# Attention values one step later in the order of scores, in a fused layer kernel

### What does this kernel compute?

```python
# a mixture-of-experts block, then attention, a scan and a routed FFN; the change lies in attention
B, N, C = x.shape                      # 2, 1024, 256; H = 16 heads of D = 16
q = _rms_norm(q)
k = _rms_norm(k)
attn = jnp.einsum('bhnd,bhmd->bhnm', q, k) * scale
attn = jax.nn.softmax(attn, axis=-1)
y = jnp.einsum('bhnm,bhmd->bhnd', attn, v)
vnorm = jnp.linalg.norm(v, axis=-1, keepdims=True)
Vn = v / jnp.maximum(vnorm, NORM_EPS)
y = y - jnp.sum(y * Vn, axis=-1, keepdims=True) * Vn
```

### Which lines change?

It moves the values of every group later against the scores: sets 0 to 12 stand behind units 6, 8, ... 30, and the last three behind 31, 33 and 35, that is behind units 1 and 3 of the next group for the last two. The two transposes of the output move from units 3 and 4 to 4 and 5. In group 0 the sets stand behind 7, 8, 10, 12 and so on, where they stood behind 7, 8, 9, 10, 12.

```diff
-VALUES_AFTER = [5, 6] + [2 * v + 4 for v in range(2, LT + LT)]
-FIRST_VALUES_AFTER = [7, 8, 9, 10] + [2 * v + 4 for v in range(4, LT + LT)]
-TURN_AFTER = [3, 4]
+VALUES_AFTER = [2 * v + 6 for v in range(13)] + [31, 33, 35]
+FIRST_VALUES_AFTER = [7, 8] + VALUES_AFTER[2:]
+TURN_AFTER = [4, 5]
```

### Where does the old version spend its time?

One profiled execution on the slowest core, in us unless ns is written; L12 is line 12 of the kernel. 1 busy time (PEld: TensorE's weight loads), 2 busy tenths in 40 slices (PEclk: granted clock), 3 DMA queues, 4 the chain that ended last, 5 costly groups with the idle time before them and its releaser, 6 DMA issues.

```text
span 829.1 us, 13128 instructions
## 1 busy us (share of the span) xinstructions
PE 791.7 (95%) x4452; PEld 519.2 (63%) x4452; DVE 468.9 (57%) x865; ACT 523.0 (63%) x696; POOL 248.3 (30%) x308
## 2 busy tenths in 40 slices
PE   8999999998999999999999999999799799999994
PEld 5778888887777877233333233234646488888884
DVE  3887666468866660652321122021466489999994
ACT  4432222463232236999999999996454288888883
POOL 5343444224433410500000001000000356777762
PEclk9999999999999999999999999999999899999999
DMA  9131111100233504055462353100197921111000
GB/s 255 19 71 59 43 35 49 51 23 29 78 126 127 102 17 60 1 77 142 88 128 38 40 77 55 23 1 1 52 326 248 377 79 51 52 49 51 25 11 1
DMA packets 52682, 64.99 MB, mean 78 GB/s; under 512 B 15889, under 2 KB 43929, under 8 KB 52636
## 3 DMA queue, kind: packets, MB, share of 16 engines
q1 hardware_dynamic: 44564, 55.96, 26.9%
q0 software_dynamic: 3312, 6.31, 2.5%
q10 hardware_dynamic: 4760, 2.12, 0.9%
HBM read 51.52 MB, written 15.60 MB: 81 GB/s over the span
## 4 chain that ended last, share of the span: by engine, by line
PE 80%; DVE 9%; ACT 4%; issue 3%; DMA 2%; ACTq 1%; DVEq 1%; POOLq 0%
PE psum L1608 43%; PE psum L1713 15%; PE psum L1700 12%; PE psum L1950 2%; PE psum L1850 2%; DVE w_lo L1481 2%; DVE hl L1037 1%; PE psum L1799 1%; PE psum L1864 1%; DVE hh L1186 1%; PE psum L1671 1%; ACT w_hi L978 1%; DVE ssum L1226 1%; DMA time_bias<-in_L_cond_time_b 1%; DMA xs<-x_d,token_s 1%
## 5 line engine op out<-in xcount | busy, mean ns | idle before, releaser
L824 ACT ACTIVATE pexp<-psum 128x1024 f32<-128x1024 f32 x256 | 238.6, 1151 | 7.6 <-PE psum L1700 7.4
L811 ACT ACTIVATE hid<-psum,b_col 128x512 f32<-128x512 f32 x96 | 66.0, 688 | 160.8 <-PE psum L1608 105.5
L1713 PE MATMUL psum<-pexp,v_ones 128*32 128x512 f32 x1024 | 136.4, 605 | 0.7 <-ACT pexp L824 0.7
L1700 PEld LDWEIGHTS psum<-q_stack,k_stack 48*128 48x128 f32 x512 | 45.6, 183 | 127.0 <-ACT pexp L824 109.3
L1700 PE MATMUL psum<-q_stack,k_stack 48*128 48x512 f32 x512 | 111.5, 480 | 2.9 <-DVE parts L1295 2.9
L1186 DVE TENSOR_SCALAR hh<-hid,scale_col 128x341 fp32r<-128x341 f32 x192 | 71.5, 414 | 69.5 <-ACT hid L811 52.9
L1037 DVE SCALAR_TENSOR_TENSOR hl<-hid,scale_col,hh 128x341 fp32r<-128x341 f32 x192 | 95.4, 538 | 3.4
L1302 DVE COPY yT<-psum 128x512 f32<-128x512 f32 x16 | 11.1, 691 | 131.3 <-PE psum L1713 131.3
L1608 PE MATMUL psum<-hh,w2h 128*128 128x512 f32 x192 | 76.6, 399 | 4.0 <-DVE hl L1037 3.7
L1608 PE MATMUL psum<-x_hi,w1h 128*128 128x512 f32 x192 | 77.0, 401 | 0.6 <-DVE x_lo L1051 0.5
L1608 PE MATMUL psum<-hh,w2l 128*128 128x512 f32 x192 | 75.0, 391 | 0.0
(11 more groups left out here) (281 smaller groups left out, 1457.9 us busy)
## 6 DMA issues: line engine op xcount, KB each, us to landing
w_all<-in_L_ffn_W SPq DMA_DIRECT2D x16, 1024.0 KB, 13.0
raw<-in_L_cond_ew SPq DMA_DIRECT2D x32, 256.0 KB, 3.1
parts_d<-parts SPq DMA_DIRECT2D x8, 1024.0 KB, 4.1
q_stack<-parts_d SPq DMA_DIRECT2D x48, 128.0 KB, 4.6
k_stack<-parts_d SPq DMA_DIRECT2D x48, 128.0 KB, 7.3
raw<-in_L_cond_sw SPq DMA_DIRECT2D x16, 256.0 KB, 3.6
x_d<-x_tm SPq DMA_DIRECT2D x2, 1024.0 KB, 5.0
x_d<-x_tm ACTq DMA_DIRECT2D x4, 512.0 KB, 3.6
```

Of the source, the lines that this page charges most:

```text
L811: act.activation(hid[k % 4][:], bank(k % 4), ACT.Gelu_apprx_tanh, bias=b1_col[:, bass.ds(4 * q + k // 2, 1)]).then_inc(gelu_done, 1)
L824: act.activation(pexp[mt % 2][:, 2 * j:2 * j + 2, 512 * h:512 * h + 512], psum[:, 2 * r:2 * r + 2, :], ACT.Exp, scale=D ** -0.5)\
L1700: ins = pe.matmul(psum[:, 2 * r + lane, :], k_stack[i][rows, j, mt * P:(mt + 1) * P], q_stack[i][rows, j, 512 * h:512 * h + 512], start=Tr ...
L1713: ins = pe.matmul(psum[VW * j:VW * j + VW, 6 + h, :], v_ones[i][:, mt, j, :], pexp[mt % 2][:, j, 512 * h:512 * h + 512], start=(mt == 0), ...
```

### How fast was the old version?

| what | value |
|---|---|
| time, median of 3 runs | 831.3 us (831.15 to 832.24) |
| profiled execution, its own time | 830.84 us |
| span of the profiled execution | 829.1 us |
| TensorE (PE) busy | 791.7 us, 95% of the span |
| ScalarE (ACT) busy | 523.0 us, 63% |
| VectorE (DVE) busy | 468.9 us, 57% |
| exponentials, L824, 256 of them | 238.6 us busy |
| scores, L1700, matmuls | 111.5 us busy |
| values, L1713, matmuls | 136.4 us busy |
| granted TensorE clock | 0.99 of full speed |

### What was expected?

The prediction took ScalarE's exponentials to pace attention, stopping where TensorE's scores come late. Its terms, 5 x 0.37 + 0.79 - 0.2 = 2.4 us, taken from 831.3 us gave 828.9 us, range 827.8 to 830.4 us.

### Faster or slower?

New time over old: 0.997, so close to no change.

The new order takes 828.98 us (median of 16 runs) against 831.38 us for the kernel before (16 runs): ratio 0.997, 95% interval 0.9956 to 0.9983, or 1.4 to 3.7 us less.

What follows compares the result with a forecast made beforehand.

Steps and rivals of the forecast that it cites:

- the gain at five of the seven changes: Group changes except those after groups 1 and 2: the stop shrinks from 0.40 to about 0.03 us, 0.37 us gained each.
- two waits of 0.185 us: TensorE ahead of a group change: it waits 0.185 us per ordinary pair of units; filling two pairs' waits gives 0.37 us.
- the idle time as the price of a stop: ScalarE at group changes: the marked idle counted as the stop, 0.40 us before and about 0.03 us after.
- The pace of 0.9225 us: ScalarE in attention: 32 exponentials of one group back to back in 29.52 us, 0.9225 us a unit.
- the changes after groups 1 and 2: Groups also carrying query and key transposes: TensorE not caught up by unit 30, no wait left to fill, no gain expected.
- 0.79 us from group 0: Group 0: the sets behind units 9 and 10 come apart, removing stops of 0.39 and 0.40 us.
- 0.2 us as lost at the end of the last group: End of attention: one set more behind the last scores, estimated as 0.2 us lost.
- the stages behind attention only to shift: Stages after attention: they wait for its end and should only shift; no term in the sum.
- The other outcome: Sets behind 30 and 31 add 0.40 us at all seven changes, old stop stays: 833.3 us; slower by over 0.2%, chance 0.05.

### Why the prediction came out right in its time, and where it was wrong

The prediction said 828.9 us and the kernel takes 828.98 us. The main cause of the gain is the one it named. ScalarE's exponentials pace attention, and TensorE feeds them with scores, one unit of scores for each exponential; a group of heads has 32 units, and unit 32 is the first of the next group. At every change from one group of heads to the next TensorE fell behind, because two whole sets of values stood behind neighbouring units just after two units with transposes. The new order takes one of these two places away and gives one at unit 31 instead, just ahead of the change, where TensorE had been waiting. In the old order TensorE waited 0.27 us between units 31 and 32 and 0.08 us between 33 and 34; in the new one it waits in neither place, and the period, the time from one change to the next, falls by the same 0.35 us, from 29.92 to 29.57 us. That this is TensorE's backlog, and no wait for the old group's output to be read back, was shown by making one of the neighbouring sets shorter with the order left as it was: with half its columns it took 0.42 us less and the period fell by 0.42 us, to 29.50 us. With the old order one unit later as a whole, so that the neighbours still stood behind the change, the period was 29.92 us again, with idle times of 0.40 us.

That the medians differ by just the 2.4 us of the prediction is in part luck. Runs of the new kernel alone lie between 825.12 and 831.41 us, attention became 2.88 us shorter and not 2.4, and several terms of the sum missed, some high and some low. Point by point:

- The prediction took the gain at five of the seven changes as two waits of 0.185 us, 0.37 us. Measured were 0.33 us after groups 0 and 3 and 0.35 us after groups 4 to 6. But the step "two waits of 0.185 us" was right only in its sum. The two waits were 0.27 and 0.08 us; with the set at unit 31 put one unit later, only the small one was filled and the period fell by 0.08 us, not by 0.185 us.
- It took the idle time as the price of a stop: 0.40 us at a change before, and about 0.03 us after. That failed. 0.40 us was only what the timeline marks as idle. With both neighbouring sets of the old order halved, the period was 29.33 us, which is the pace of ScalarE with no scores late, 0.9166 us a unit; by that a change cost 0.59 us before and still costs 0.24 us. The pace of 0.9225 us that the prediction used, 29.52 us for 32 exponentials, held 0.19 us of this price. Both prices were too low by about 0.2 us, and this cancels in the difference.
- It expected nothing from the changes after groups 1 and 2, as TensorE would have no wait left to fill there. Each gained 0.07 us (unit 16 to unit 16 of the next group: 32.66 and 32.64 us before, 32.59 and 32.57 us after, by the starts of exponentials). TensorE still had one wait of 0.08 us there, and it was filled. The idle fell from 0.40 to 0.24 us, which overstates the gain.
- It expected 0.79 us from group 0, the idle of its two stops. The stops cost 1.03 us: from unit 6 to unit 16 of group 0 the kernel before took 10.14 us, the new one 9.11 us, and the new one with group 0's old list put back 10.14 us. It is the same wrong price: behind the second stop the exponential started 1.43 us after the one before it, 0.51 us more than the pace of 0.9166 us, and 0.40 us of that was marked as idle.
- It took 0.2 us as lost at the end of the last group, where one set more stands behind the last scores. Nothing was lost. The copy that follows stands 1.80 us behind the last exponential in both kernels. TensorE's timeline shows why, the kernel before first and the one after second:

```profile
571.30 1.06 PE L1713 MATMUL psum<-pexp,v_ones 128*32 128x512 f32 x8 [0.75 <-ACT pexp L824]
```

```profile
567.46 2.87 PE L1713 MATMUL psum<-pexp,v_ones 128*32 128x512 f32 x24
```

  Before, the last set waited 0.75 us for the last exponential; after, three sets run without a gap, and the set that was added fills that wait too.

- It expected the stages behind attention only to shift. In the two profiled executions they took 256.0 us before and 258.7 us after, with a lower granted TensorE clock after (0.89 of full speed between 575 and 665 us, against 0.92); the last section has the other kernels. Whether the new order has a part in that is not shown.

So the prediction's sum of 2.4 us was low for attention, which became 2.88 us shorter: 0.2 us at the end that were not lost, 0.24 us more in group 0 and 0.14 us in groups 1 and 2, less 0.15 us at the five changes. The medians show 2.40 us with an interval of 1.4 to 3.7 us, which holds both. The other outcome that the prediction named, a second stop of 0.40 us behind units 30 and 31 at every change, did not come: that place shows no idle time at any of the seven changes.

### What carries over to other kernels?

Where a pacing engine is fed by one that has little room, look for the waits of the feeder just ahead of the place where it falls behind, read their sizes one by one, and move work into them; here a move that filled no wait gained nothing at the changes. Price a stop by the period from one change to the next, against that of an undisturbed stretch, and not by the idle time that the timeline marks. To make work lighter in an experiment, shorten what the engine streams and check the lighter piece's own time before reading the result.

### What was unexpected of the hardware?

- Exponentials overlap. One alone takes 1.02 to 1.03 us, but the undisturbed pace was 0.9166 us, and starts run ahead of ends: 0.90 us apart, with lengths that grew to 1.41 us before and 1.61 us in the run with both sets halved. A late unit first uses up this lead and is marked as idle only beyond it. The Trainium skill, page "ScalarE: Activation LUTs", section "What ACT_TABLE_LOAD costs", says that back-to-back activations overlap by about 93 ns; the pace here bears that out, 1.02 - 0.917 = 0.10 us.
- Two of four heads took as long as four, 0.98 for 0.99 us, while half the columns took 0.57 us: the heads' outputs lie in different groups of 32 partitions and their matmuls run side by side. The Trainium skill, page "TensorE: Matmul & The Clock Gate", section "Measured speedup vs the span model", says of matmuls packed in this way that the span is about that of one matmul; the trace agrees, with 0.01 us more for two heads more.
- The same instructions behind attention, from the copy that follows it to the end of the span, took 256.0 us (829.1 - 573.05) in the profile of before and 258.7 us (829.7 - 571.01) in that of after, and the granted TensorE clock goes with it over all eight kernels. Between 575 and 665 us it was, as a mean of its two levels (2.4 GHz, which is full speed, and 1.2 GHz), 0.94 of full speed where that part took 255.5 and 255.6 us (sets 0 and 1 halved; the old order one unit later), 0.92 where it took 256.0 us (before; the new order with group 0's old list), 0.91 where it took 257.1 and 257.7 us (set 1 with half its columns; set 1 with half its heads), and 0.89 where it took 258.2 and 258.7 us (the new order with one wait filled; the new kernel). In attention, from 326 to 570 us, TensorE was busy 241.1 of 244 us and the clock was 1.00, before and after. The old order stands at 255.5 to 257.7 us and the new one at 256.0 to 258.7 us; these overlap, so the difference isn't put down to the change, and why the clock was lower in one kernel than in another stays open. The window from 575 to 665 us, kernel before and kernel after (busy time of TensorE matmuls, weight loads, VectorE, ScalarE and GpSimd, then granted clock, share of the DMA engines and GB/s):

```profile
575.00:665.00 90.00, 77.33 (x352) 51.28 (x351) 49.10 (x95) 37.55 (x60) 8.32 (x10) 0.92 0.69 238
```

```profile
575.00:665.00 90.00, 77.46 (x331) 49.95 (x330) 48.14 (x93) 36.98 (x59) 8.35 (x10) 0.89 0.68 235
```
